# A two-layer graph network on one core: set-up reordered, 48 chunks of layer 1 counted in layer 0, and h of layer 1 fetched through other buffers

### What does this kernel compute?

```python
def _layer(h, edge_feats, src, dst, deg, iso, Wn, Ws, Wi, num_nodes):   # 6250 nodes, 100000 edges, D = 128
    msg = (h[src] + edge_feats) @ Wn.T
    agg = jax.ops.segment_sum(msg, dst, num_segments=num_nodes)
    agg = agg / jnp.maximum(deg, 1.0)[:, None]
    self_msg = jnp.where(iso[:, None], h @ Wi.T, h @ Ws.T)
    x = agg + self_msg
    return jnp.where(x >= 0, x, RRELU_SLOPE * x)
deg = jax.ops.segment_sum(jnp.ones(src.shape[0], dtype=node_feats.dtype), dst, num_segments=num_nodes)
iso = deg == 0
h0 = jnp.maximum(_layernorm(x, axis=-1), 0.0)
h1 = _layer(h0, edge_attr, src, dst, deg, iso, Wn0, Ws0, Wi0, num_nodes)
out = x + _layer(h1, edge_attr, src, dst, deg, iso, Wn1, Ws1, Wi1, num_nodes)
```

### What was edited?

The set-up on VectorE is reordered: the normalisation, the table of lanes and the flag's checks are interleaved differently, the copies of the low indices move from ScalarE to VectorE, those of the weights from VectorE to ScalarE, and the counts are cleared by ScalarE instead of GpSimd. Of h only the first part is made ahead of the ticks in layer 0; the subtractions come in ticks 1, 4, 7, ... 28, the second of them writes the third part itself, and a layer's first products wait for the steps that they read. Layer 0 counts 456 chunks instead of 408: groups 35, 36, 34 and 37 follow group 33, and the adds of group 34 wait until all pieces of layer 0 are unpacked. Layer 1 has 8 ticks without chunks and then 60 with one. Its h is loaded in steps into the three edge buffers, three of them ahead of the end of layer 0, and its parts are made in ticks 1 to 10. The gathered groups of layer 1 are spread over 270 ticks instead of 300.

The diff, cut to its core:

```diff
+    GROUP_ORDER = list(range(DENSE[0])) + [DENSE[0] + 1, DENSE[0] + 2, DENSE[0]] + list(range(DENSE[0] + 3, DENSE[1]))
+    EARLY = 4 * CHUNKS
+    assert start_of(DENSE[0] + 1) >= BLOCK * (MIXED_B[0] + 1)
+    CHUNK0 = (0, CHUNKS * DENSE[0] + EARLY, CHUNKS * DENSE[1])
+    def chunk_of(i):
+        return CHUNKS * GROUP_ORDER[i // CHUNKS] + i % CHUNKS
+    def counted(s, dense):
+        s = min(s, dense - 1)
+        return CHUNKS * (max(i for i, g in enumerate(GROUP_ORDER) if g <= s) + 1)
+    STEP_ORDER = ([0, 1, 2, 3, 4], [0, 1, 3, 2, 4])
+    PART_WORK = [(0, 0), (1, 0), (0, 1), (2, 0), (1, 1), (3, 0), (2, 1), (4, 0), (3, 1), (4, 1)]
+    def steps_for(r):
+        return (2, 4, 5)[r]
     def make_plan(layer, piece0, event0, e0, block0):
         p = Plan()
         dense, mixed_b = DENSE[layer], MIXED_B[layer]
...
-        p.c0 = CHUNKS * DENSE[0] * layer
-        p.n_chunks = CHUNKS * dense - p.c0
-        pe, dve = Line(14, 2, p.n_chunks), Line(16, 8, p.n_chunks)
+        p.c0 = CHUNK0[layer]
+        p.n_chunks = CHUNK0[layer + 1] - p.c0
+        p.t0 = 8 * layer
+        until = p.t0 + p.n_chunks
+        pe, dve = Line(14, 2, p.t0, until), Line(16, 8, p.t0, until)
         first_b = MIXED_B[0] if layer else 0
...
-        span = 300 if layer else p.n_chunks + 20
+        p.parts_at = {(1 + (1 if layer else 3) * i): w for i, w in enumerate(PART_WORK)}
+        for t in p.parts_at:
+            dve.full[t] += 15
...
-            return CHUNKS * (min(final_group(b), dense - 1) + 1) - p.c0 + 2 if built else (14 if not layer else 0)
+            return p.t0 + counted(final_group(b), dense) - p.c0 + 2 if built else 0
...
         piece_end, unpacked = {}, {}
         n_u, n_p, done, free, t = 0, 0, 0, 0, 0
         while n_p < len(p.pieces):
-            if n_u < len(p.pieces) and t >= ready(p.pieces[n_u][0]) and t >= free and (
+            m = p.pieces[n_u][0] if n_u < len(p.pieces) else 0
+            pace = 1 if layer and m == 0 else 2
+            if n_u < len(p.pieces) and t >= (1 if pace == 1 else ready(m)) and t >= free and (
                     n_u < PIECES or piece_end.get(n_u - PIECES, t) < t):
                 p.unpack_at.setdefault(t, []).append((n_u, 0))
-                p.unpack_at.setdefault(t + 2, []).append((n_u, 1))
-                unpacked[n_u] = t + 2
-                free = t + 4
+                p.unpack_at.setdefault(t + pace, []).append((n_u, 1))
+                unpacked[n_u] = t + pace
+                free = t + 2 * pace
                 n_u += 1
...
+        STEP_W = NB * 2 * D
+        h1_sb = [rows_space[:, 3 * CHUNKS * D + i * STEP_W:3 * CHUNKS * D + (i + 1) * STEP_W] for i in range(3)]
+        def step_rows(layer, k):
+            if layer:
+                return h1_sb[k % 3]
+            return x_sb[:, NB * k:NB * (k + 1), :].rearrange("p b n -> p (b n)")
+        def step_parts(layer, part, k):
+            c = STEP_ORDER[layer][k]
+            return h_parts[:, part, 2 * NB * c:2 * NB * (c + 1), :].rearrange("p t d -> p (t d)")
         OVER = GROUP + 64
...
         def chunks_for(layer, m):
             _, b, _ = plans[layer].order[m]
-            return CHUNKS * min(final_group(b) + 1, DENSE[layer])
+            return counted(final_group(b), DENSE[layer])
+        def stored_blocks(blocks):
+            last = max(plan0.stage_of[b] for b in blocks)
+            return [16 * sum(i % 2 == n for i in range(last + 1)) for n in range(2)]
         def folds_for(v):
...
+            def load_step(k):
+                c = STEP_ORDER[1][k]
+                sp.wait_ge(e_u, plan1.event0)
+                for n, stored in enumerate(stored_blocks(range(NB * c, NB * c + NB))):
+                    sp.wait_ge(b_out[n], stored)
+                if k >= 3:
+                    sp.wait_ge(s_part[2], STEPS + k - 2)
+                sp.dma_start(h1_sb[k % 3].rearrange("p (b n) -> p b n", b=NB), h_rows[1][:, c * NB:(c + 1) * NB, :]
+                             ).then_inc(s_x[c], 16)
...
-                        sp.wait_ge(k_used, plan.piece0)
-                        for i in range(2):
-                            sp.wait_ge(b_out[i], 16 * ((BLOCKS + 1 - i) // 2))
-                        for c in range(STEPS):
-                            sp.dma_start(x_sb[:, c * NB:(c + 1) * NB, :], h_rows[1][:, c * NB:(c + 1) * NB, :]
-                                         ).then_inc(s_x[c], 16)
                         for i in range(2):
                             load_block_x(BLOCKS + i)
+                        for k in range(3, STEPS):
+                            load_step(k)
...
                                 load_edges(m + 3)
+                        if not layer and t == max(plan.copy_at) + 1:
+                            for k in range(3):
+                                load_step(k)
...
             pool.memset(acc[:, :, :, :], 0.0)
-            pool.memset(acc_d[:, :, :], 0.0)
-            pool.memset(packed[:, :, :], 0).then_inc(s_zeroed, 1)
+            pool.memset(acc_d[:, :, :], 0.0).then_inc(s_zeroed, 1)
             def gather(layer, s, q, to, s_done):
...
             act.wait_ge(s_eps, 1)
+            act.activation(space[:, PARTS_W:].bitcast(i32), ones[:, 0:1].broadcast_to([P, PACKED_W]), ACT.Copy, scale=0.0
+                           ).then_inc(s_zeroed, 1)
...
                                ).then_inc(s_src_out, 1)
-            def part_of_h(layer, part, c):
+            def part_of_h(layer, part, k):
                 if part:
-                    act.wait_ge(s_rest[part - 1], layer * STEPS + c + 1)
+                    act.wait_ge(s_rest, layer * STEPS + k + 1)
                 elif layer:
+                    c = STEP_ORDER[1][k]
                     act.wait_ge(s_x[c], (48 if c == STEPS - 1 else 32))
-                act.activation(h_parts[:, part, 2 * NB * c:2 * NB * (c + 1), :].rearrange("p t d -> p (t d)"),
-                               x_sb[:, NB * c:NB * (c + 1), :].rearrange("p b n -> p (b n)"),
-                               ACT.Copy).then_inc(s_part[part], 1)
+                    act.wait_ge(k_used, plan1.piece0)
+                else:
+                    act.wait_ge(s_norm, k + 1)
+                act.activation(step_parts(layer, part, k), step_rows(layer, k), ACT.Copy).then_inc(s_part[part], 1)
+            for k in range(STEPS):
+                part_of_h(0, 0, k)
...
                 for layer in range(2):
                     plan = plans[layer]
-                    if not layer:
-                        act.wait_ge(s_h0, 16 * STEPS)
-                        act.wait_ge(s_tables, 1)
-                    for part in range(3):
-                        for c in range(STEPS):
-                            part_of_h(layer, part, c)
-                    act.wait_ge(s_part[2], STEPS * (layer + 1))
                     for t in range(plan.ticks):
+                        if layer:
+                            for k in [k for u, (k, half) in plan.parts_at.items() if not half and max(u - 2, 0) == t]:
+                                part_of_h(layer, 0, k)
+                        if t in plan.parts_at and not plan.parts_at[t][1]:
+                            part_of_h(layer, 1, plan.parts_at[t][0])
+                        if t == min(plan.unpack_at):
+                            act.wait_ge(s_part[2], STEPS)
...
+            moments(0)
+            moments(1)
+            normal(0)
+            dve.wait_ge(s_lo_t, 1)
+            for i in range(2):
+                dve.tensor_copy(s_lo[:, 6 * i:6 * i + 6, :],
+                                p_all[0:1, 6 + i, 0:6 * GROUPS].rearrange("o (q s) -> o q s", q=6)).then_inc(s_lo_out, 1)
+            moments(2)
+            normal(1)
+            dve.wait_ge(s_lo_all, 1)
+            for i in range(2):
+                dve.tensor_copy(lo_all[:, 6 * i:6 * i + 6, :],
+                                p_all[:, 4 + i, 0:6 * GROUPS].rearrange("p (q s) -> p q s", q=6)).then_inc(s_lo_sb, 1)
+            moments(3)
+            normal(2)
+            moments(4)
+            normal(3)
...
+            normal(4)
...
-            def rest_of_h(layer, part, c):
-                dve.wait_ge(s_part[part], layer * STEPS + c + 1)
-                piece = x_sb[:, NB * c:NB * (c + 1), :].rearrange("p b n -> p (b n)")
-                dve.tensor_tensor(piece, piece, h_parts[:, part, 2 * NB * c:2 * NB * (c + 1), :].rearrange(
-                    "p t d -> p (t d)"), ALU.subtract).then_inc(s_rest[part], 1)
+            def rest_of_h(layer, k, half):
+                rows = step_rows(layer, k)
+                dve.wait_ge(s_part[half], layer * STEPS + k + 1)
+                if not half:
+                    dve.tensor_tensor(rows, rows, step_parts(layer, 0, k), ALU.subtract).then_inc(s_rest, 1)
+                else:
+                    dve.tensor_tensor(step_parts(layer, 2, k), rows, step_parts(layer, 1, k), ALU.subtract
+                                      ).then_inc(s_part[2], 1)
...
+            def add_counts(i):
```

(169 more changed lines are left out.)

8 lines of the change are left out of this document (1 added, 7 removed).

### What does the profiler show before the change?

How to read it: one execution, slowest core, us unless ns; L and a number is a source line. 1 busy time by engine, 2 the same in 40 slices (tenths; PEclk the granted TensorE clock), 3 DMA queues, 4 the chain that set the end, 5 groups by cost and what they waited for, 6 DMA issues and landing times. The chain is left out here.

```text
span 1164.5 us, 26008 instructions
## 1 busy us (share of the span) xinstructions
PE 947.0 (81%) x9038; PEld 722.0 (62%) x9038; DVE 671.0 (58%) x2148; ACT 535.1 (46%) x542; POOL 654.7 (56%) x653
## 2 busy tenths in 40 slices
PE   1206898898978998979989981488699999999995
PEld 1103465676656676747756770266478888888883
DVE  6697676777766777768778424776742212222213
ACT  2660326155151462444351724535456666666741
POOL 5047776666565666757754005777777656464300
PEclk9999998899979899979999995598799999999998
DMA  5334757666566676687575315222236675767510
GB/s 152 113 117 133 219 177 211 183 214 206 167 202 179 214 235 184 206 229 229 174 220 175 93 33 171 53 65 57 80 89 186 200 217 166 219 176 216 150 38 23
DMA packets 160756, 185.39 MB, mean 159 GB/s; under 512 B 15872, under 2 KB 137200, under 8 KB 160626
## 3 DMA queue, kind: packets, MB, share of 16 engines
q1 hardware_dynamic: 136940, 138.52, 39.5%
q0 software_dynamic: 20480, 41.98, 13.2%
q10 hardware_dynamic: 3206, 3.20, 0.9%
HBM read 143.88 MB, written 39.77 MB: 158 GB/s over the span
## 5 line engine op out<-in xcount | busy, mean ns | idle before, releaser
L761 POOL DMA_INDIRECT rows_space<-h_rows,idx x640 | 637.9, 997 | 440.3 <-issue 184.1
L1463 PE MATMUL p_all<-x_space,space 128*128 128x256 bf16 x4500 | 574.9, 278 | 2.2 <-ACT x_space L872 2.2
L1463 PEld LDWEIGHTS p_all<-x_space,space 128*128 128x128 bf16 x4500 | 448.9, 100 | 94.0 <-issue 8.6
L872 ACT ACTIVATE x_space<-space 128x2176 bf16<-128x2176 uint8 x180 | 348.7, 1976 | 49.6 <-PE p_all L1463 23.9
L1399 PE MATMUL p_all<-hot_space 128*128 128x238 bf16 x516 | 191.6, 375 | 139.3 <-DVE hot_space L1101 85.3
L1120 DVE TENSOR_TENSOR space<-space,p_all 128x238 f32 x516 | 204.4, 396 | 165.0 <-PE p_all L1399 121.0
L855 ACT ACTIVATE u_sb<-p_all 128x257 f32<-128x257 f32 (+2 forms) x89 | 28.3, 318 | 333.7 <-PE p_all L1412 175.9
L1399 PEld LDWEIGHTS p_all<-hot_space 128*128 128x128 bf16 x516 | 58.4, 114 | 187.1 <-DVE hot_space L1101 99.0
L1196 DVE SCALAR_TENSOR_TENSOR y<-p_all,met,mean 128x128 f32<-128x128 f32 x100 | 30.3, 344 | 184.5 <-ACT mean L895 184.5
L1412 PE MATMUL p_all<-rows_space,hot_space 128*32 128x128 f32 x2844 | 117.4, 302 | 1.0 <-issue 0.8
L1412 PEld LDWEIGHTS p_all<-rows_space,hot_space 128*32 128x32 f32 x2844 | 80.1, 120 | 33.6 <-issue 32.1
(11 more groups left out here) (139 smaller groups left out, 609.1 us busy)
## 6 DMA issues: line engine op xcount, KB each, us to landing
rows_space<-in_edge_attr SPq DMA_DIRECT2D x65, 768.0 KB
count_units<-space SPq DMA_DIRECT2D x24, 1088.0 KB, 9.8
space<-count_units SPq DMA_DIRECT2D x24, 1088.0 KB, 8.3
rows_space<-h_rows,idx POOLq DMA_INDIRECT x640
h_in<-h_rows SPq DMA_DIRECT2D x50, 128.0 KB
e_in<-e_sums SPq DMA_DIRECT2D x50, 128.0 KB, 3.1
h_rows<-x_space SPq DMA_DIRECT2D x5, 640.0 KB, 3.3
e_sums<-acc SPq DMA_DIRECT2D x25, 128.0 KB, 1.7
```

Of the source, the lines that this page charges most:

```text
L761: pool.indirect_dma_start(out=to[:, q, :], out_offset=None, in_=h_dram[layer][:, :], in_offset=bass.IndirectOffsetOnAxis(ap=idx[:, s, q:q ...
L872: act.activation(piece_sb[:, n % PIECES, 0:g, half * UNIT_C:(half + 1) * UNIT_C], packed_u8[:, 0:g, at:at + UNIT_C, r], ACT.Copy).then_inc ...
L1463: ins = nc.tensor.matmul(p_prod[mg % 2], h_parts[:, part, GT * r + g, :], piece_sb[:, n % PIECES, g, :], start=(r == 0 and i == 0), stop=( ...
```

### How fast was the old version?

| | before |
|---|---|
| time, median of 3 runs | 1165.9 us |
| the profiled execution: its own time / span | 1166.71 us / 1164.5 us |
| PE busy | 947.0 us (81%) |
| DVE busy | 671.0 us (58%) |
| ACT busy | 535.1 us (46%) |
| POOL busy | 654.7 us (56%) |
| DMA | 185.39 MB, mean 159 GB/s |

### What was expected?

Chunk hand-overs between VectorE and TensorE were taken to bound the counting, and TensorE the stretch behind layer 1's last chunk. The terms, 52 + 19 + 13 - 12 - 4 = 68 us less, gave 1098 us, between 1075 and 1125.

### Faster or slower?

Run time went down by 4.4%.

The changed kernel takes 1115.55 us (median of four runs, 1114.51 to 1116.71) against 1166.88 us for the kernel before in the same session: a ratio of 0.956, 95% interval 0.9542 to 0.9578, 51 us less. The profiled execution spans 1114.0 us, 50.5 us less than before.

The account below looks back on a forecast made before the run.

Parts of the forecast that it names:

- the chunk ticks of layer 1: Layer 1's counting: 60 chunks instead of 108 behind 8 ticks of products alone, so 40 ticks of 1.29 us go, 52 us.
- the border between the layers: Last row of layer 0 to layer 1's first chunk tables: 25 us shrink to an estimated 6, so 19 us go.
- layer 0's tail: End of layer 0: gets 48 chunks, shared by TensorE and VectorE with the last products, estimated at 12 us more.
- the set-up: Ahead of the first chunk: 14.1 us of subtractions move, about 10 come back, reordering gives about 9; net 13 us less.
- The fall-back: Layer 0's tail runs 48 chunks at full 1.40 us, 67 us more; gathers bound layer 1's drain; about 1172 us; slower, chance 0.03.
- The drain: Behind layer 1's last chunk: TensorE full until near the end, no product removed; the gathers' 4 us more is judged here.
- the gathers: Layer 1's gathers, spread over fewer ticks, were estimated to cost 4 us more.

### Why was the prediction right on the time, and which of its terms were mis-sized?

The prediction was 1098 us, between 1075 and 1125, from a sum of 68 us; measured were 1115.55 us, 51 us less than before, inside the range and 17 us above the forecast. Two terms, the chunk ticks of layer 1 and the border between the layers, gave 24 us less than forecast. That the sum is off by 17 only is in part luck: layer 0's tail cost 4 us less and the set-up gave 2 more.

**The main cause.** The kernel is faster because 48 of layer 1's 108 chunks left its chunk phase, and because its first chunk comes earlier. Cut at common events of the two traces, the chunk phase of layer 1 went from 124.6 to 80.2 us (44.4 us), and the count of layer 0 ended 15.0 us earlier (653.8 to 638.8). Against this stand 7.7 us in layer 0's tail, where the moved chunks now lie, and 3.6 us behind the last chunk; the border between the layers gave only 2.5. With the 48 chunks put back into layer 1 and all else kept the kernel took 1136.4 us: 21 of the 51 us hang on the move (30 up to the start of the last product, behind which that kernel ends 11 us sooner), and the other 30 on the rest of the change, half of them on the set-up.

**The set-up: right, 13 us predicted, 15.0 measured.** That the subtractions moved into the ticks come back there in part held: the first chunk is 25.9 us earlier, and 7.6 us are lost again by chunk 36 and 3.3 more by chunk 408. With the subtractions put ahead of the ticks again the first chunk came 14.5 us later, but chunk 36 only 4.4 later and the whole 3.5 us later by the span. So the pieces within the ticks are worth about 4 us, at the edge of the noise, and the reordered set-up 11.

**Layer 0's tail: right in kind, 12 us predicted, 7.7 measured.** From chunk 408 to the last row it took 53.8 us before and 61.5 after, with 48 chunks more in it: 0.16 us a chunk, because VectorE had 14.6 us of work in those 54 us and TensorE was not full either (45.0). The fall-back in which the chunks cost their full 1.40 us each there did not come (its 1172 us is also more than the prediction's terms add up to: 1153 with 67 us in place of the 12).

**The price of a chunk tick in layer 1: mis-sized, and the larger step that failed.** The prediction took 1.29 us a tick (129 us for the 100 matmuls recorded from 741 to 870 us) and 40 ticks saved net of 8 without chunks, 52 us; for 48 chunks less that is 62 us. Measured were 44.4. First, its stretch was too long. The last chunk was added at 859.6 us, so the stretch held 10 us without a chunk, and the same 100 matmuls stand in 119 us (columns: stretch, us, PE, PEld, granted clock, DMA share, GB/s):

```profile
741.00:860.00 119.00, 37.01 (x100) 11.34 (x99) 0.83 0.25 66
```

From the first add to the last, 107 chunks ran in 124.6 us, 1.16 us each. The 48 that went were cheaper still: the first 48 took 53.5 us (735.0 to 788.5), 1.11 each, and eight of them, ahead of the first product, 7.8 us (from the add at 737.66 us to that at 745.42). Second, the 60 chunks that stayed got dearer: from the first of them to the last it took 71.1 us before and 80.2 after, 1.36 us each. These 9.1 us more leave 44.4 of the 53.5. VectorE works 3.4 us more in them and is idle 5.7 more.

Denser products explain only part of it. The products of that stretch before, in the changed kernel and with the 48 chunks put back:

```profile
788.50:859.60 71.10, 41.35 (x299) 30.69 (x300) 0.86 0.26 68
725.20:805.40 80.20, 55.15 (x387) 40.38 (x388) 0.89 0.25 66
759.70:837.00 77.30, 41.84 (x299) 30.82 (x300) 0.85 0.24 70
```

With the chunks put back the same 60 chunks meet 299 products as before, not 387, and still take 77.3 us. So 6.2 of the 9.1 us come without the move, from other parts of the change, and 2.9 are left for the move and its products. What that kernel shares with the changed one in this stretch is more gathered sums, 120 of their matmuls instead of 96, since layer 1's gathers are spread over 270 ticks instead of 300; that these cause the 6.2 us was not tried alone. VectorE's waits for a chunk's count from TensorE in the same three stretches (total, times, longest) go the same way, 0.26, 0.39 and 0.36 us a chunk:

```profile
DVE space L1120 <- PE p_all L1399: 15.4, 20, 2.4
DVE space L1204 <- PE p_all L1486: 23.0, 30, 1.4
DVE space L1204 <- PE p_all L1486: 21.3, 26, 2.0
```

Without 288 of the 300 matmuls of layer 1's first two blocks the 60 chunks took 74.1 us, 6.1 less than in the changed kernel, but that does not give the products' price: TensorE's granted clock in that phase was then 0.70 instead of 0.89, and the matmuls of the gathered sums took 0.36 us each instead of 0.28.

**The border: mis-sized, and the second step that failed.** The prediction saw 25 us between the last row of layer 0 and the first chunk tables of layer 1 and left 6 of them, plus 8 ticks without chunks at 1.29 us, 16 in all. From the last row to the first add it went from 27.4 to 24.9 us. The prediction counted the loads and the pieces made within the ticks and did not add up ScalarE's work. In program order ScalarE has the copies that split h (ten, the last behind the first add), six unpackings of block 12 and two clears there, and the first add of layer 1, now of group 38, needs the first clear: it waits 3.4 us for it, while ScalarE works 24.8 of the 28 us from 697 to 725. That is shown: without copies and subtractions the first add came 15.2 us behind the last row and the whole took 12 us less; without the subtractions alone 23.1 us and 2.7 us less, so the copies hold it. What the early loads give is 8 us: with all loads behind the last store ScalarE's first copy started 9.6 us later and the kernel took 1123.7 us. And the border as a hole comes with the move: with the 48 chunks back in layer 1 the first add came 0.6 us behind the last row, since the chunks no longer stand behind block 12's clears. Its work does not vanish there, for the first 48 chunks then took 68.1 us instead of the 53.5 of the kernel before, with the splitting of h among them.

The Trainium skill ("ScalarE: Activation LUTs", section "What ACT_TABLE_LOAD costs") states 186 ns and 0.833 ns a column for an ACTIVATE with immediate scale and bias, with about 93 ns of overlap back to back. This trace agrees: 1.27 us for 1280 columns and 2.00 for 2176, where these figures give 1.25 and 2.00. The Trainium skill ("Perfetto Trace Analysis", section "Tensor Engine Instruction (MATMUL, LD_WEIGHTS)") calls ScalarE's and VectorE's queues strictly first in, first out. The trace agrees: a subtraction of the split whose input was ready at 720.7 us ran at 725.10, behind the add that had waited 3.4 us for the clear.

**The drain: right in size, its cause not shown.** Behind the last chunk about 2100 products remain in both kernels (14 of the 17 blocks, not twelve as the prediction said); from the last chunk to the last product's start it took 281.3 us before and 283.5 after. With 1.4 us more behind it this is the 3.6 us that the prediction put at 4 for the gathers; that the gathers cause them was not tried.

### What carries over to other kernels?

Work moved from a stage where each step is a hand-over between two engines into one whose engines have room can be nearly free (0.16 us a chunk here). Size the gain by the steps that go, in a stretch that ends with the last of them (53.5 us for the 48 chunks here, not 62), and then look at the steps that stay: the other 60 took 9.1 us more. An experiment that puts only the move back tells what belongs to it; here 6.2 of these 9.1 us did not. Where a border between stages is shortened, add up every engine's program order across it: here ScalarE's copies, unpackings and clears filled it once the loads and subtractions were out of the way.

### What did the runs show of the hardware?

An experiment that takes TensorE work away can lower the clock of what is left: without 288 matmuls TensorE was busy 48.7 of 74 us in layer 1's chunk phase at a granted clock of 0.70, against 70.0 of 81 us at 0.89 with them. In the stretch from the last row to the first add of layer 1, the clock was 0.50 in the kernel before, with 0.6 us of matmuls in 27 us, and 0.65 in the changed one, with 8.2 in 24; 0.50 of full speed is the 1.2 GHz level.
